# Three-layer decoder on one core: layer 1's keys turned by the DMA block exchange instead of by TensorE, and a new order in the first batches and the last steps

**Profiler page.** One profiled execution on the slowest core, in us unless ns is written; L12 is line 12 of the kernel. 1 busy time (PEld: TensorE's weight loads), 2 busy tenths in 40 slices (PEclk: granted clock), 3 DMA queues, 4 the chain that ended last, 5 costly groups with the idle time before them and its releaser, 6 DMA issues.

```text
span 1388.5 us, 26058 instructions
## 1 busy us (share of the span) xinstructions
PE 1364.5 (98%) x7855; PEld 1199.9 (86%) x7855; DVE 1046.0 (75%) x1892; ACT 842.7 (61%) x2886; POOL 599.2 (43%) x945
## 2 busy tenths in 40 slices
PE   8999999999999998999999999999999999999998
PEld 7888888888888887988888888888888888888887
DVE  5777777777777777777677687786877877778888
ACT  5545454545454555567677666676766767666543
POOL 1313131313131327564455454544545545456765
PEclk9999999999999999999999999999999999999999
DMA  7343434343434354466776667767766667667001
GB/s 250 91 115 90 117 91 114 91 113 91 113 91 113 91 144 115 121 177 187 211 206 186 169 197 208 203 191 193 199 193 186 199 184 204 190 196 228 33 16 47
DMA packets 162952, 206.57 MB, mean 149 GB/s; under 512 B 18352, under 2 KB 115376, under 8 KB 162480
## 3 DMA queue, kind: packets, MB, share of 16 engines
q1 hardware_dynamic: 162864, 205.63, 52.7%
HBM read 129.53 MB, written 76.02 MB: 148 GB/s over the span
## 4 chain that ended last, share of the span: by engine, by line
PE 86%; DVE 6%; POOL 3%; issue 2%; ACT 2%; DMA 1%; SPq 0%; POOLq 0%; DVEq 0%; ACTq 0%
PE ps L620 23%; PE ps L545 18%; PE ps L523 12%; PE ps L506 11%; PE ps L605 9%; PE ps L579 6%; PE ps L572 3%; PE ps L672 1%; PE ps L574 1%; POOL pr L1477 1%; ACT pr L876 1%; DVE PL L1091 1%; ACT pr L952 1%; PE ps L702 1%; DVE junk L1155 1%
## 5 line engine op out<-in xcount | busy, mean ns | idle before, releaser
L1475 POOL TENSOR_TENSOR pr<-pr,rsum 128x128 f32<-128x128 f32 (+1 forms) x128 | 66.4, 519 | 670.8 <-DVE rsum L1200 670.8
L620 PE MATMUL ps<-woH,OH 128*128 128x512 f32 x512 | 201.9, 394 | 3.6 <-DVE OL L1091 2.7
L876 ACT ACTIVATE pr<-ps,nbias,qsc 128x256 f32<-128x256 f32 x256 | 141.2, 562 | 104.3 <-DVE nbias L1326 102.8
L620 PE MATMUL ps<-woL,OH 128*128 128x512 f32 x512 | 200.7, 392 | 0.0
L620 PE MATMUL ps<-woH,OL 128*128 128x512 f32 x512 | 200.2, 391 | 0.0
L797 ACT ACTIVATE OH<-ps 128x512 fp32r<-128x512 f32 x128 | 76.8, 600 | 162.3 <-PE ps L605 162.3
L1477 POOL TENSOR_SCALAR pr<-pr,rsum 128x128 f32<-128x128 f32 (+1 forms) x384 | 171.1, 461 | 0.0
L1229 DVE STREAM_TRANSPOSE pT<-pr 128x512 f32<-128x512 f32 (+1 forms) x125 | 121.4, 971 | 45.8 <-POOL pr L1477 45.8
L545 PE MATMUL ps<-wkH,xH 128*128 128x256 f32 x512 | 150.7, 294 | 3.1 <-DVE VL L1091 3.1
L545 PE MATMUL ps<-wkH,xL 128*128 128x256 f32 x512 | 145.4, 284 | 0.0
L545 PE MATMUL ps<-wkL,xH 128*128 128x256 f32 x512 | 145.3, 284 | 0.0
(11 more groups left out here) (169 smaller groups left out, 4196.3 us busy)
## 6 DMA issues: line engine op xcount, KB each, us to landing
turned_p<-pT SPq DMA_DIRECT2D x244, 128.0 KB, 2.5
PT<-turned_p SPq DMA_DIRECT2D x61, 512.0 KB, 3.6
turned_qk<-qkT SPq DMA_DIRECT2D x256, 96.0 KB, 2.1
QKt<-turned_qk SPq DMA_DIRECT2D x64, 384.0 KB, 3.7
rawq<-in_wq SPq DMA_DIRECT2D x64, 256.0 KB, 3.3
rawko<-in_wo SPq DMA_DIRECT2D x64, 256.0 KB, 4.1
turned_p<-pT SPq DMA_DIRECT2D x256, 64.0 KB, 1.8
PT<-turned_p SPq DMA_DIRECT2D x64, 256.0 KB, 2.7
```

The lines of the kernel that those rows point to most:

```text
L620: mm = pe.matmul(ps[:, B_Y, :], l, r, start=n == 0 and i == 0, stop=n == HPG - 1 and i == 2)
L876: x = act.activation(pr[:, h, :].rearrange("p (j k r) -> p k j r", j=2, k=4), keys, ACT.Exp, bias=nbias[:, h:h + 1], scale=qsc[:, b % 2, h ...
```

**Starting point.**

| what | before |
|---|---|
| time, median of 3 | 1390.73 us |
| profiled execution, its own time | 1390.27 us |
| span of that execution | 1388.5 us |
| TensorE busy | 1364.5 us (98%) |
| VectorE busy | 1046.0 us (75%) |
| ScalarE busy | 842.7 us (61%) |
| GpSimd busy | 599.2 us (43%) |
| mean granted TensorE clock | 0.995 |
| chain of waits that ended last | TensorE 86%, VectorE 6%, GpSimd 3% |
| DMA share in layer 1's slices | 0.3 to 0.4, in layer 2's 0.6 to 0.7 |

**Task.**

```python
def attn(x, w_qkv, w_o):                  # layer 1: self-attention
    q, k, v = split(x @ w_qkv)            # 32 query heads, 8 key and value heads
    scores = einsum('bqhgd,bkhd->bhgqk', q, k) * 128 ** -0.5
    attn = softmax(scores + bias)         # ALiBi on the square root of the distance, causal
    return einsum('bhgqk,bkhd->bqhgd', attn, v) @ w_o

def xattn(x, ctx, Wq, Wk, Wv, Wo, qw, kw):  # layer 2: keys and values of ctx and x
    kv = concatenate([ctx, x], axis=1)
    q, k, v = rms_norm(x @ Wq, qw), rms_norm(kv @ Wk, kw), kv @ Wv
    return einsum(softmax(q k^T * scale), v) @ Wo

x = layernorm(x + attn(x))
x = layernorm(x + xattn(x, ctx))
x = layernorm(x + ffn(x))                 # gated, weights tiled four times, with LoRA terms
```

**Patch.** Layer 1's keys now go through the block exchange. VectorE transposes the 32x32 blocks of the raw key of step s+2 into a fifth tile of `pT`, behind the four tiles of probabilities of step s; the DMAs of that step carry five tiles instead of four (80 KB for each of the four writes, 320 KB for the read); ScalarE and VectorE read the key's high and low parts from `PT` in the step before the one that uses it. Only the keys of steps 0 and 1 are still turned by TensorE. Keys and values are projected three steps ahead instead of two, and the double projection in step 60 is gone. The splits of the next group's query weights lie two steps later (`WQ_LAG`), and those of the key weights one step earlier on ScalarE. In the last steps the order of splits, sums and norms on ScalarE, VectorE and GpSimd changes, and six filler transposes are added on TensorE in step `TAIL`.

```diff
-LAST_KV = STEPS - 4
+EARLY_O = STEPS - 4
 O_ORDER = (2, 3, 0, 1)
 X2_LATE = 5
 WARM_UP = 18
...
+WQ_LAG = 2
...
+TILES = (HPG + 1, HPG * 2)
...
+        values = [tuple(v.rearrange("p v j d -> p (v j) d").unsqueeze(2) for v in (VH, VL)), tuple(v[:, 0].rearrange("p h n -> p (h n)").rearrange("p (v j d) -> p v j d", v=B, j=2) for v in (QH, QL))]
...
+            if a == 0:
+                return PT[:, 0:TILES[0] * S].rearrange("p (q h c) -> p h q c", q=4, c=32)[:, 0:HPG]
+            return PT[:, 0:TILES[1] * S].rearrange("p (q h j c) -> p j h q c", q=4, h=HPG, c=32)[:, j]
+
+        def turned_k():
+
+            return PT[:, 0:TILES[0] * S].rearrange("p (q h c) -> p h q c", q=4, c=32)[:, HPG]
+
+        def key_by_pe(s):
+
+            return isinstance(s, int) and 0 <= s < 2
...
+        def wq_block(g, b):
+
+            return b - (0 if peeled(g) and g == G - 1 else WQ_LAG)
...
-            return live(g, b, 2) and not (peeled(g) and B * g + b == LAST_KV + 1)
-
-        def kv_two(g, b):
-
-            return peeled(g) and B * g + b == LAST_KV
+            return live(g, b, 3) and not (peeled(g) and B * g + b < -1)
+
+        def kv_early(g, b):
+
+            return peeled(g) and -2 <= B * g + b < 0
...
-                n = HPG * (a + 1) * S
+                n = TILES[a] * S
...
+                if a == 0 and not (isinstance(s, int) and s == 0):
+                    sp.wait_ge(dve_k[0], min(s + 2, STEPS) if isinstance(s, int) else s + 2)
...
-                early_kv = peeled(g) and s == -2
                 if live(g, b, 0):
                     scores(0, g, b)
-                if early_kv:
+                if kv_early(g, b):
                     project_kv(0, g, b, 2)
                 if live(g, b, -2):
                     weigh_values(0, s - 2, b - 2)
                 if q_live(0, g, b):
                     project_q(g, b)
-                if live(g, b, 1):
+                if live(g, b, 1) and key_by_pe(s + 1):
                     turn_keys(g, b)
-                if kv_one(g, b) and not early_kv:
-                    project_kv(0, g, b, 2)
+                if kv_one(g, b):
+                    project_kv(0, g, b, 3)
                 if peeled(g) and s in NORM_TURN[0]:
                     turn_norm(NORM_TURN[0][s])
                 crossing(second, g, b)
                 if live(g, b, -2):
                     project_out(0, g, b)
-                if kv_two(g, b):
-                    project_kv(0, g, b, 3)
...
+                if s == TAIL:
+                    keep_warm(6, B_T)
...
-                if live(g, b, 1):
-                    act.wait_ge(kt_done, s + 2)
-                    need(act, sc_done[0], s)
-                    high(KHL[:, (b + 1) % 2, 0, 0:S], ps[:, B_T, 0:S]).then_inc(act_k[0], 1)
+                if kv_early(g, b):
+                    high_new_values(0, s + 2, b + 2)
                 if q_live(0, g, b):
                     _, half, m = q_block(g, b)
                     act.wait_ge(q_done[0], s + 5)
                     high(QH[:, half, m], ps[:, q_bank(g, b), :], SCALE).then_inc(act_q[0], 1)
+                if live(g, b, 1):
+                    need(act, sc_done[0], s)
+                    if key_by_pe(s + 1):
+                        act.wait_ge(kt_done, s + 2)
+                        high(KHL[:, (b + 1) % 2, 0, 0:S], ps[:, B_T, 0:S]).then_inc(act_k[0], 1)
+                    else:
+                        act.wait_ge(p_in[0], 16 * s)
+                        high(KHL[:, (b + 1) % 2, 0, 0:S].rearrange("p (q c) -> p q c", q=4), turned_k()).then_inc(act_k[0], 1)
                 if kv_one(g, b):
-                    high_new_values(0, s + 2, b + 2)
+                    high_new_values(0, s + 3, b + 3)
                 if live(g, b, -1) and not (peeled(g) and s == STEPS):
                     high_probs(0, s - 1)
                 crossing(second, g, b)
-                if b == 5 and live(g, b, 0) and not last:
+                if b == 4 and live(g, b, 0):
                     split_wkv(g + 1)
-                if kv_two(g, b):
-                    high_new_values(0, s + 3, b + 3)
-                    split_wkv(g + 1)
-                if b < 4 and refills(0, g):
-                    split_wq(g + 1, b)
+                if 0 <= wq_block(g, b) < 4 and refills(0, g):
+                    split_wq(g + 1, wq_block(g, b))
                 if b == 1 and live(g, b, 0):
                     split_wo(0, g)
                 if last and b < NC:
...
                     act.wait_ge(q_done[1], s + 4)
                     for m in WQ_ORDER:
                         split_wq(w + 1, m)
-                if peeled(g) and g == G - 1 and b in (3, 4):
-                    if b == 3:
-                        act.wait_ge(in_w13, 16)
-                        act.wait_ge(dve_wo, 2 * 2 * G)
-                        act.wait_ge(pool_wo, 2 * 2 * G)
-                    high(wgH[:, b - 3], wraw[:, b - 3]).then_inc(ff_wH, 1)
+                if peeled(g) and s == TAIL - 2:
+                    act.wait_ge(in_w13, 16)
+                    act.wait_ge(dve_wo, 2 * 2 * G)
+                    act.wait_ge(pool_wo, 2 * 2 * G)
+                    split_wg(0)
...
-                if s + 1 < STEPS:
+                if TAIL < s < STEPS - 1:
...
+                if s == STEPS - 1:
+                    for k in range(3):
+                        split_w2(k)
...
+                out = pT[:, 0:TILES[a] * S].rearrange("p (k m c) -> p k m c", k=4, c=32)
+                if a == 1:
+                    dve.transpose(out, pr[:, :, :].rearrange("p h (j k r) -> p k (h j) r", j=2, r=32)).then_inc(dve_tp[1], 1)
+                    return
+                x = dve.transpose(out[:, :, 0:HPG], pr[:, :, 0:S].rearrange("p h (k r) -> p k h r", r=32))
+                if live(g, b, 2):
+                    dve.wait_ge(act_kv[0], s + 3)
+                    x = dve.transpose(out[:, :, HPG:HPG + 1], kraw[:, b % 2, 0:1].rearrange("p j (k r) -> p k j r", r=32))
+                x.then_inc(dve_tp[0], 1)
...
-                if live(g, b, 1):
-                    dve.wait_ge(act_k[0], s + 2)
-                    low(KHL[:, (b + 1) % 2, 1, 0:S], ps[:, B_T, 0:S], KHL[:, (b + 1) % 2, 0, 0:S]).then_inc(dve_k[0], 1)
+                if kv_early(g, b):
+                    low_new_values(0, s + 2, b + 2)
                 if q_live(0, g, b):
                     _, half, m = q_block(g, b)
                     dve.wait_ge(act_q[0], s + 5)
                     dve.scalar_tensor_tensor(out=QL[:, half, m], in0=ps[:, q_bank(g, b), :], scalar=SCALE,
                                              in1=f32(QH[:, half, m]), op0=ALU.mult, op1=ALU.subtract).then_inc(dve_q[0], 1)
+                if live(g, b, 1):
+                    dve.wait_ge(act_k[0], s + 2)
+                    keys = [KHL[:, (b + 1) % 2, i, 0:S] for i in range(2)]
+                    if key_by_pe(s + 1):
+                        low(keys[1], ps[:, B_T, 0:S], keys[0]).then_inc(dve_k[0], 1)
+                    else:
+                        high, lows_ = (k.rearrange("p (q c) -> p q c", q=4) for k in keys)
+                        low(lows_, turned_k(), high).then_inc(dve_k[0], 1)
                 if live(g, b, 0):
                     turn_blocks_p(0, g, b)
                 if kv_one(g, b):
-                    low_new_values(0, s + 2, b + 2)
+                    low_new_values(0, s + 3, b + 3)
                 if live(g, b, -1) and not (peeled(g) and s == STEPS):
                     low_probs(0, s - 1)
                 crossing(second, g, b)
-                if b == 5 and live(g, b, 0) and not (peeled(g) and s == LAST_KV + 1):
-                    split_wkv(g + 1)
-                if b < 2 and refills(0, g):
-                    split_wq(g + 1, b)
                 if live(g, b, -2):
                     residual(0, g, b)
+                if 0 <= wq_block(g, b) < 2 and refills(0, g):
+                    split_wq(g + 1, wq_block(g, b))
                 if peeled(g) and s - 2 >= STEPS - B and live(g, b, -2):
                     norm_stats(0, s - 2 - (STEPS - B))
-                if kv_two(g, b):
-                    low_new_values(0, s + 3, b + 3)
...
+                if s == TAIL:
+                    low_outputs(1, s - 2, b - 2)
                 if s < STEPS:
                     maximum(g, b)
                 if s > TAIL:
                     lora_low(s - TAIL - 1)
-                low_outputs(1, s - 2, b - 2)
+                    low_outputs(1, s - 2, b - 2)
                 if s + 1 < STEPS:
                     low_queries_keys(g, b)
                 if s + 2 < STEPS:
                     query_sums(g, b)
                 if s == TAIL:
+                    norm_stats(1, 2)
                     split_wg(0)
```

(70 more changed lines are left out.)

**Estimate beforehand.** TensorE, busy 98% of the span, was taken to bound the kernel. Gains of 7 + 4.5 + 1.4 us made about 12 to 13 us, of which 12 were kept: 1379 us, range 1373 to 1387.

**Effect.** About level: a run takes 0.31% more time than it did.

The changed kernel takes 1394.21 us (median of 11 runs, 1392.73 to 1396.71) against 1390.16 us for the kernel before in the same comparison (11 runs, 1388.99 to 1392.02): ratio 1.0031, 95% interval 1.0022 to 1.0040. It is slower by 4 us, where 12 us less were forecast.

A forecast was written before the change was run, and what follows sets the result against it.

The forecast's parts named there:

- The added work is on engines with room: Engines other than TensorE: the work the change adds there fits in their room; no cost in the sum.
- The key transposes: Layer 1: 62 of 64 key transposes leave TensorE, about 0.11 us each, a gain of 7 us.
- The first batches: Start of layer 1: counted as nothing, since step 2's key needs the first exchange, landing about when TensorE finishes earlier work.
- the wait for the second key: First batches of layer 1: this TensorE wait was to go, with no gain counted.
- The stage change: Double projection's 3.1 us wait for the values' low part, plus 1.7 us of lowered clock: a gain of 4 to 5 us.
- With one projection a step it should go: At the double projection: the 3.1 us gap, with its clock loss, should vanish, giving 4 to 5 us.
- The last steps: The 2.1 us gap there, which also lowers the clock: 2 us gained, less 0.6 us for six fillers.
- The strongest counter-case: Layer 1: key lands after scores should start, half a microsecond in 60 steps, 30 us, near 1410 us; slower 0.08.

**Why the prediction was wrong.**

**What made the kernel slower: one layer norm moved on GpSimd, 5.5 us.** The change applies the last batch's layer norm of layer 1 after GpSimd's whole share of layer 2's step 2, 11 us later than before (621.5 against 610.7 us); the lines that do it are not among those of the diff shown. TensorE turns that batch right ahead of step 3's scores, waits 4.3 us for it, and its clock falls to a mean of 0.91 over 20 us. With this one move undone the changed kernel took 1388.62 us instead of 1394.21 us, 0.13% under the kernel before (interval 0.04 to 0.22%); with this move alone the kernel before went to 1394.95 us. The prediction did not price it at all: its sum has no term for anything moved on GpSimd, and of that engine it says only "The added work is on engines with room". GpSimd is busy for 43% of the span, but an engine with that much room still runs its own program in order, and what counted was the place of one instruction. That instruction took 2.1 us in its old place and 3.1 us in the new one, beside VectorE's low parts of the probabilities; so about 1 us of the wait is its greater length, the cause of which was not tested.

**The key transposes: 0.11 us each, right; 7 us in all, wrong.** The prediction took 0.11 us for a transpose from the distance of its neighbours' starts, and not the 0.27 us of its record. In six of the eight steps of a group the changed kernel is faster by 0.10 to 0.13 us. But from step 3 to step 58, where 55 times 0.11 make 6.1 us, only 3.55 us came. The rest was lost in two steps of each group, 1.2 us in the sixth steps and 1.3 us in the seventh. In the sixth, the projection three steps ahead needs the next group's key weights one step sooner and waits for their low part. In the seventh, in five of the seven groups, VectorE's low part of the probabilities falls together with GpSimd's split of query weights and takes up to 1.75 us instead of 0.67: 5 of the 53 between 60 and 520 us took over 1.6 us, and none did in the kernel before or with all keys turned by TensorE. In one more, the exchange landed late, for a reason that was not tested, and 0.47 us were lost. When VectorE's split of the key weights was moved to the end of the fifth step, the sixth step's 0.15 us came back, and the seventh lost 0.8 to 1.0 us more than in the changed kernel (one run, 1399.57 us). That a busy engine's neighbours "have room" said nothing of when they use it.

**The first batches: counted as nothing, 2.1 us lost.** Step 3 begins 3.56 us later, and 1.44 us of that is a projection done here instead of at the end. The prediction said that "the wait for the second key" goes, and put nothing against it for step 2's key, as the first exchange lands about when TensorE is through. But the 1.5 us wait on record stood at 34.3 us, ahead of the scores of step 2: it was the wait for that very key. It did not go, it grew to 2.75 us, and one of 1.0 us for step 1's key came. With step 2's key turned by TensorE as well (and the last seven), the wait was 1.1 us and step 3 began 1.5 us earlier. The projection added ahead of the first scores also brought a wait of 1.1 us for the values before it.

**The stage change: 4 to 5 us forecast as a gain, 2.1 us lost.** Steps 58 to 62 of layer 1 take 0.7 us longer than before, with 1.4 us of work less, which moved to the start. The step that failed reads "With one projection a step it should go". The 3.1 us wait for the values' low part did go with the double projection, but it only named the instruction at which TensorE met the end of a chain. Steps 60 and 61 have no queries to project, so TensorE runs out of work while the other engines still go from scores to maximum, exponentials, sums, normalising, transposes and low parts, each in order. Before, VectorE made that low part at 548.8 us, right behind its transpose at 548.1 us, which had waited 1.29 us for GpSimd. After, TensorE waits at the same place for the key (1.0 us) and for the probabilities (2.0 us). In steps 58 to 62 all waits sum to 3.7 us before and 4.8 us after. With all keys turned by TensorE they are 5.0 us, and with only the last ones 4.6 us, so the exchange isn't their cause. The clock is the larger part of the loss. At 554 us in the changed kernel, at a granted clock of 0.50, 128x512 matmuls start 0.43 us apart, and 0.23 us at 545 us, at full speed. The mean over 545 to 555 us is 0.74 after and 0.83 before; with all keys on TensorE it stayed at 1.00, at waits as long, and the same steps then lost 0.3 us instead of 2.1. With the norm put back alone, which leaves these steps as they are, it was 0.85. How the clock falls after a gap thus varied from execution to execution, and what decides it was not settled. Nor was a shorter form of this chain tried; that it is the limit is read from the timelines.

**The last steps: 1.4 us forecast, 1.8 us came, in part by luck.** The 2.1 us wait for the outputs' low part is down to 0.2 us; a new one of 1.8 us, for a load that the third layer needs (`apad`), takes its place. All waits there together went from 7.3 to 6.2 us. The prediction also counted the low clock behind the old gap as a gain. But in the kernel before with only the norm moved, which has the same gap of 2.15 us, the clock stayed at 1.00, and its last steps ended 1.2 us sooner with nothing changed in them. So most of the 1.8 us can be the clock of one execution.

**The strongest counter-case was another one.** It was a key landing late in 60 steps for 30 us. In the middle the key was nearly always ready with 1 to 2.3 us to spare, 0.4 us at the least. So this part of the prediction held: it had the key split by about 2 us ahead of the next scores, and at 314 us it was ready 2.1 us ahead of them.

In all: the changed kernel with every key turned by TensorE took 1395.03 us, against 1394.21 with the exchange. That is 0.8 us, within the scatter of the runs, where 7 us were forecast. Without the moved norm the change is a gain of 1.7 us (0.6 to 3.1 by its interval), where 12 were forecast: the prediction would have been wrong without the norm too, by the waits and the clock that it left out of the other terms.

**What to carry to other kernels.**

A change with many edits is priced edit by edit, on every engine: for each instruction that changes its place in an in-order program, ask who waits for it and when that wait would now end. A wait names the instruction that came last, not the chain that made it late; before a gap is counted as a gain, look for what would end last once that instruction is out of the way. And where an engine is full, work taken off it returns only as long as the engines beside it keep their timing.

**What the runs showed of the hardware.**

A two-input elementwise operation of VectorE with both inputs in SBUF (128x512, fp32r, 0.67 us alone) took 1.74 us when it started 0.10 us after a two-input one of GpSimd (1.29 us long), and 1.06 us when it started 0.77 us after one. When VectorE started 0.11 us ahead, it kept its 0.67 us and GpSimd took 1.71 us. These times fit, within 0.15 us, a second operation that waits for the first to end rather than sharing with it. So an order turned by 0.2 us moves a whole operation's time from the engine with room to the one on the path: in the kernel before, all 12 splits of GpSimd between 60 and 520 us took 1.74 us and VectorE lost nothing. The Trainium skill, "SBUF — State Buffer", section "SBUF: two separate sides", says that such operations of the two engines hold a shared pair of ports for the whole instruction while the other is blocked; these traces agree, to the same 0.15 us.

The same gap on TensorE need not bring the same clock. Ahead of the same matmul in the last steps it waited 2.15 us in the kernel before (until 1275.6 us) and in that kernel with the norm moved (until 1282.1 us). In the first the granted clock was 0.66 in the 5 us around the gap's end, in the second 1.00. The stretches, first of the kernel before, then of the one with the norm moved:

```profile
1275.00:1280.00 5.00, 4.42 (x12) 3.54 (x13) 5.00 (x8) 3.41 (x10) 2.90 (x4) 0.66 1.01 348
```

```profile
1281.00:1286.00 5.00, 3.86 (x21) 3.37 (x22) 4.97 (x10) 3.45 (x10) 2.82 (x4) 1.00 0.93 290
1286.00:1291.00 5.00, 4.29 (x32) 3.74 (x30) 3.69 (x7) 3.50 (x8) 4.89 (x7) 1.00 1.01 394
```
